# One block for the key/value sums and the last stage, a plain-order subtraction, and a new order of steps

## The diff under test

The two blocks become one. The scratch of the key/value stream moves from Wo to W2, so W2's expert weights are loaded after the stream; the stream's PSUM banks are numbered anew. Steps of pair 0's edge softmax are put between steps of the stream. ScalarE first writes the row of shifts out wide in f16 (`widen`), VectorE subtracts it in place and in plain order, and the exponential reads with a stride and writes c-d order. The bodies of TensorE, ScalarE and VectorE have a new order; the second tile's weighted sums move to the next pair's body. The first lines of the diff only move code.

```diff
-        ek = wo_flat[:, 0:3 * TP].rearrange("p (s n) -> p s n", s=3)
+        ws = W2[:, :, :, :].rearrange("p e k d -> p (e k d)")
+        ek = ws[:, 0:3 * TP].rearrange("p (s n) -> p s n", s=3)
...
+        edge_base = wo_flat[:, CH * T:CH * T + CH * T // 2].bitcast(F16).rearrange("p (d c) -> p d c", c=CH)
...
+                load_front(0)
+                sp.wait_ge(m_copied, 4 + HEADS1)
+                sp.dma_start(W2[:, :, :, :], a["L1_ffn_w2"].rearrange("e (k p) d -> p e k d", p=P))\
+                    .then_inc(load_experts1, 16)
...
             @block.gpsimd
                 gather_h(pool, 0, 0, 0)
                 gather_h(pool, 1, 1, 0)
+                with pool.Fori(1, LAST // 2) as m:
+                    gather_h(pool, m * 2, 0, m)
+                    gather_h(pool, m * 2 + 1, 1, m)
+                gather_h(pool, LAST, 0, LAST // 2)
...
             @block.tensor, body
-                    hidden(j, 0)
-                    hidden(j, 1)
-                    turn_weights(j)
-                    expert_biases(j)
-                    for e in range(EX):
-                        ...
-                        if e == 0 and ahead: turn_max(j + 2, 0)
-                        if e + 2 < EX: hidden(j, e + 2)
-                        if e == 0 and front: mixer(j + 1)
-                        if e == 0 and ahead: shift_row(j + 2, 0)
-                        if e == 3 and ahead: weighted_sums(j + 2, 0, odd); turn_max(j + 2, 1)
-                        if e == 3 and front: turn_x3(j + 1)
-                        if e == 4 and front: logits(j + 1)
-                        if e == 4 and ahead: shift_row(j + 2, 1)
-                        if e == EX - 1 and ahead: weighted_sums(j + 2, 1, odd)
+                    hidden(j, 0); turn_weights(j); hidden(j, 1); expert_biases(j)
+                    if front: weighted_sums(j + 1, 1, 1 - odd)
+                    out_of(0); hidden(j, 2)
+                    if front: mixer(j + 1)
+                    if ahead: turn_max(j + 2, 0)
+                    out_of(1); hidden(j, 3); out_of(2); hidden(j, 4)
+                    if ahead: shift_row(j + 2, 0)
+                    out_of(3); hidden(j, 5); out_of(4); hidden(j, 6)
+                    if front: turn_x3(j + 1)
+                    out_of(5)
+                    if front: logits(j + 1)
+                    hidden(j, 7)
+                    if ahead: turn_max(j + 2, 1)
+                    out_of(6)
+                    if ahead: shift_row(j + 2, 1); weighted_sums(j + 2, 0, odd)
+                    out_of(7)
+                firsts = {13: turn_max, 15: shift_row, 22: turn_max, 24: shift_row}   # steps of the stream
+                    if s == 20:
+                        weighted_sums(0, 0, 0)
...
             @block.scalar
+                def widen(i, u):
+                    t = 2 * i + u
+                    wait(act, c_row, t + 1)
+                    wait(act, c_P, t)
+                    act.copy(edge_base, col(ps[3][:, P:P + T], CH)).then_inc(c_wide, 1)
                 def edge_exp(i, u):
-                    act.activation(edge_p[:, u, :, :], edge_p[:, u, :, :], ACT.Exp,
+                    wait(act, c_agg, t - 1)
+                    act.activation(edge_p[:, u, :, :], edge[:, u, :, :].rearrange("p d c -> p c d"), ACT.Exp,
                 body
-                    copy_weights, gelu 0-3, edge_exp(j + 2, 0), tanh(j + 1), gelu 4-5, normalize_x3(j + 1),
-                    copy_x3(j + 1), gelu 6-7, edge_exp(j + 2, 1), router_exp(j + 1), hand_on(j + 1)
+                    copy_weights, gelu 0-2, tanh(j + 1), gelu 3-4, widen(j + 2, 0), gelu 5, normalize_x3(j + 1),
+                    copy_x3(j + 1), gelu 6, edge_exp(j + 2, 0), router_exp(j + 1), gelu 7, hand_on(j + 1),
+                    widen(j + 2, 1), edge_exp(j + 2, 1)
...
             @block.vector
                 def edge_weights(i, u):
-                    dve.tensor_tensor(edge_p[:, u, :, :], edge[:, u, :, :].rearrange("p d c -> p c d"),
-                                      mid(ps[3][:, P:P + T], CH), ALU.subtract).then_inc(c_P, 1)
+                    wait(dve, c_wide, t + 1)
+                    dve.tensor_tensor(edge[:, u, :, :], edge[:, u, :, :], edge_base, ALU.subtract).then_inc(c_P, 1)
                 body (add_expert(j, e) stands as e)
-                    keep_weights, add_input, one_hot(0), maxima(0), combine, 0, shift(0), ball_norm, 1,
-                    edge_weights(0), ball_scale, 2, one_hot(1), maxima(1), x3, 3, shift(1), 4, router,
-                    edge_weights(1), 5, shares, 6, 7
+                    one_hot(0), keep_weights, add_input, maxima(0), combine, ball_norm, 0, shift(0), 1,
+                    one_hot(1), ball_scale, 2, x3, 3, edge_weights(0), maxima(1), 4, router, shift(1), 5,
+                    shares, edge_weights(1), 6, 7
```

More of the change, by code:

```diff
@@ L1601, in _ @@
                 rows_low(LAST)
+        c_x = again(b_x)
+        c_xT = again(b_xT)
+        c_base = again(b_base)
+        c_idx = again(b_idx)
+        c_rows = [sem("c_rows_gathered_0"), sem("c_rows_gathered_1"), sem("c_rows_gathered_2"),
+                  sem("c_rows_gathered_3")]
+        c_hot = again(b_hot)
+        c_xb = again(b_xb)
+        c_hk = again(b_seg)
+        c_V = again(b_cnt)
+        c_vm = again(b_router)
+        c_vT = again(b_mag)
+        c_chain = again(b_hn)
+        c_dg = again(b_hnTp)
+        c_row = again(b_hnT)
+        c_E = again(b_lin)
+        c_P = again(b_x1)
+        c_agg = again(b_xf)
+        c_se = again(b_norm)
+        c_hc = again(b_nb)
+        c_ss = again(b_u)
+        c_ball = again(b_uTp)
+        c_th = again(b_uT)
+        c_lin = again(b_lg)
+        c_x3 = again(b_zs)
+        c_norm = again(b_w)
+        c_nb = again(b_wE)
+        c_u = again(b_wTp)
+        c_uTp = again(b_wT)
+        c_uT = again(b_bo)
+        c_lg = again(b_A)
+        c_zs = again(b_h1)
+        c_e = again(b_B)
+        c_top = again(b_h2)
+        c_w = again(b_Y)
+        c_w2 = again(b_acc)
+        c_wTp = again(b_x2s)
+        c_wT = again(b_normp)
+        c_b2 = again(b_nbp)
+        c_A = again(b_up)
+        c_g = again(b_x2Tp)
+        c_Y = again(b_x2T)
+        c_acc = again(b_x2Ts)
+        c_out = again(b_hr)
+        c_in = again(b_s1)
+        c_wE = again(b_in)
+        c_wide = again(b_hv)
         i_seen = sem("i_edges_seen")
@@ L1642, in _ @@
             def _(pool):
+                for semaphore in reused:
+                    pool.sem_clear(semaphore)
                 with flagged(pool):
@@ L1785, in gps_kernel @@
[L1785 to L1802, removed]
@@ L1823, in gps_kernel @@
+        k_max, k_run, k_neg, k_old = (ws[:, n:n + 3] for n in (3000, 3003, 3006, 3009))
+        k_inv = ws[:, 3012:3013]
+        x_slots = [h1, h2, uT, uTf, hnT, x2T]
         rows16 = [ring16[:, 0, :, 0:2 * ROW1], ring16[:, 1, :, 0:2 * ROW1]] \
@@ L1870, in pairs_by_two @@
             body(LAST, 0, None, False, True, False)
+        v_flat = v_all[0:T, :]
+        xf1, x4, squared = (v_flat[:, 4650 + n * 2 * D:4650 + (n + 1) * 2 * D].rearrange("p (u d) -> p u d", u=2)
+                            for n in range(3))
         with nc.Block() as block:
@@ L1886, in _, with load_front @@
                     load(p)
-                for w, name in ((W1, "L1_ffn_w1"), (W2, "L1_ffn_w2")):
-                    sp.dma_start(w[:, :, :, :], a[name].rearrange("e (k p) d -> p e k d", p=P))\
-                        .then_inc(load_experts1, 16)
+                sp.dma_start(W1[:, :, :, :], a["L1_ffn_w1"].rearrange("e (k p) d -> p e k d", p=P))\
+                    .then_inc(load_experts1, 16)
+                def load_front(i):
+                    wait(sp, made, 1)
+                    wait(sp, c_xb, i)
+                    sp.dma_start(xin[:, :, :], pair_rows(x2_d, i)).then_inc(c_x, 16)
+                    wait(sp, made, 1)
+                    wait(sp, c_hc, 2 * i)
+                    sp.dma_start(base[:, :, :], pair_rows(hbase_d, i)).then_inc(c_base, 16)
+                    wait(sp, made, 1)
+                    wait(sp, c_lin, i)
+                    sp.dma_start(xT[:, :, :], xn2T_d[:, :, bass.ds(i * TP, TP)]).then_inc(c_xT, 16)
@@ new lines, in store, with body @@
+                def store(p):
+                    wait(sp, made, 1)
+                    wait(sp, c_acc, 2 * EX * (p + 1))
+                    sp.dma_start(pair_rows(out, p), x4).then_inc(c_out, 16)
+                def body(j, front, post, ahead):
+                    if post:
+                        store(j - 1)
+                    if ahead:
+                        load_front(j + 2)
+                load_front(0)
+                sp.wait_ge(m_copied, 4 + HEADS1)
+                sp.dma_start(W2[:, :, :, :], a["L1_ffn_w2"].rearrange("e (k p) d -> p e k d", p=P))\
+                    .then_inc(load_experts1, 16)
@@ L1891, in _ @@
+                load_front(1)
+                pipeline(sp, body)
+                store(LAST)
+                sp.wait_ge(c_out, 16 * PAIRS)
```

(251 more changed lines are left out.)

108 lines of the change are left out of this document (20 added, 88 removed).

## What the kernel has to compute

```python
# graph part: 106250 edges (src, dst)
scores = h_src @ a_s + h_tgt @ a_t
mx = jnp.maximum(jax.ops.segment_max(scores, tgt, num_segments=N), -1000000000.0)
ex = jnp.exp(scores - mx[tgt])
se = jax.ops.segment_sum(ex, tgt, num_segments=N)
agg = jax.ops.segment_sum(h_src * (ex / (se[tgt] + 1e-10))[:, None], tgt, num_segments=N)
...
# linear attention: keys' softmax over all rows, then one 128x128 context
k = jax.nn.softmax(jnp.transpose(qkv[:, :, 1], (0, 2, 1, 3)), axis=2)
context = jnp.einsum('bhld,bhle->bhde', k, v)
...
# experts: 8, the best two of each row weighted
for e in range(E):
    h = jax.nn.gelu(tokens @ w1[e] + b1[e], approximate=False)
    y = h @ w2[e] + b2[e]
    out = out + combine[:, e:e + 1] * y
```

## Baseline

| what | value |
|---|---|
| median of 3 runs | 3574.0 us |
| profiled execution | 3575.47 us |
| its span in the trace | 3573.7 us |
| PE busy (TensorE matmul) | 2979.9 us, 83% |
| PEld busy (TensorE weight load) | 2437.5 us, 68% |
| DVE busy (VectorE) | 2300.4 us, 64% |
| ACT busy (ScalarE) | 1162.2 us, 33% |
| POOL busy (GpSimd) | 1946.9 us, 54% |
| DMA, mean | 103 GB/s |

### Its profile

One profiled execution on the slowest core, in us unless ns is written; L12 is line 12 of the kernel. 1 busy time (PEld: TensorE's weight loads), 2 busy tenths in 40 slices (PEclk: granted clock), 3 DMA queues, 4 the chain that ended last, 5 costly groups with the idle time before them and its releaser, 6 DMA issues. The chain is left out here.

```text
span 3573.7 us, 50002 instructions
## 1 busy us (share of the span) xinstructions
PE 2979.9 (83%) x14436; PEld 2437.5 (68%) x14436; DVE 2300.4 (64%) x6207; ACT 1162.2 (33%) x2220; POOL 1946.9 (54%) x2086
## 2 busy tenths in 40 slices
PE   3898699999999999999996457777777777777878
PEld 2554588888888888888885346666666666666667
DVE  4767656666666666666634367777777777777774
ACT  2553133333333333333332113323333333333332
POOL 1233666666666666666602576666666666666600
PEclk7999799999999999999998678989898989898989
DMA  4345433333333333333303443333333333333300
GB/s 139 94 111 176 132 103 117 109 117 109 118 109 117 109 116 111 113 115 111 117 24 115 146 110 102 102 92 103 92 100 94 102 93 99 95 100 95 98 26 9
DMA packets 234416, 369.75 MB, mean 103 GB/s; under 512 B 49022, under 2 KB 176306, under 8 KB 234287
## 3 DMA queue, kind: packets, MB, share of 16 engines
q0 software_dynamic: 86400, 236.97, 23.8%
q1 hardware_dynamic: 145376, 128.91, 12.1%
q10 hardware_dynamic: 2510, 2.56, 0.2%
HBM read 310.60 MB, written 57.70 MB: 103 GB/s over the span
## 5 line engine op out<-in xcount | busy, mean ns | idle before, releaser
L416 POOL DMA_INDIRECT ring<-xtab,idx x900 | 946.8, 1052 | 270.1 <-issue 270.1
L1346 ACT ACTIVATE h<-ps,bn 128x250 f32<-128x250 f32 x800 | 400.9, 556 | 898.5 <-PE ps L1157 713.4
L1856 POOL DMA_INDIRECT ring<-htab,idx x468 | 462.5, 988 | 145.5 <-issue 145.5
L2150 PE MATMUL ps<-W,h 128*125 128x256 f32 x1600 | 435.6, 421 | 30.6 <-ACT h L2236 27.3
L2150 PEld LDWEIGHTS ps<-W,h 128*125 128x125 f32 x1600 | 327.6, 212 | 100.9 <-issue 45.0
L2133 PE MATMUL ps<-uT,W 128*128 128x250 f32 x1600 | 391.6, 392 | 0.0
L1157 PE MATMUL ps<-h,W 128*128 128x250 f32 x1600 | 372.4, 375 | 18.6 <-ACT h L1346 18.6
L1276 PE MATMUL ps<-Wo,h 128*125 128x256 f32 x1600 | 380.2, 380 | 3.7 <-ACT h L1346 1.2
L1157 PE MATMUL ps<-uT,W 128*128 128x250 f32 x1600 | 379.1, 379 | 1.8 <-ACT h L1346 1.8
L2133 PEld LDWEIGHTS ps<-uT,W 128*128 128x128 f32 x1600 | 317.5, 201 | 41.6
L1157 PEld LDWEIGHTS ps<-h,W 128*128 128x128 f32 x1600 | 300.9, 189 | 59.2 <-issue 25.1
(11 more groups left out here) (375 smaller groups left out, 4700.2 us busy)
## 6 DMA issues: line engine op xcount, KB each, us to landing
ring<-xtab,idx POOLq DMA_INDIRECT x900
ring<-htab,idx POOLq DMA_INDIRECT x468
htab<-hrow SPq DMA_DIRECT2D x25, 252.0 KB
htab<-h SPq DMA_DIRECT2D x25, 252.0 KB
xtab<-Wo SPq DMA_DIRECT2D x25, 250.0 KB
nslow_d<-zeros SPq DMA_DIRECT2D x25, 250.0 KB
base<-nslow_d SPq DMA_DIRECT2D x25, 250.0 KB
xin<-in_x SPq DMA_DIRECT2D x25, 250.0 KB
```

The costliest lines, as they stand in the source:

```text
L416: pool.indirect_dma_start(ring16[:, u, c, 0:2 * D], None, xtab, bass.IndirectOffsetOnAxis(ap=idx[:, u, c:c + 1], axis=0)).then_inc(b_rows[ ...
L1346: act.activation(target[:, m, :], ps[bank][:, m * D:m * D + TP], ACT.Relu, bias=bn[:, layer, 1, 2 * e + m:2 * e + m + 1], scale=bn[:, laye ...
L1856: pool.indirect_dma_start(rows16[slot][:, c, :], None, htab16, bass.IndirectOffsetOnAxis(ap=idx[:, slot, c:c + 1], axis=0)).then_inc(c_row ...
L2150: last = pe.matmul(ps[4 + e % 2][0:T, u * D:u * D + D], src[:, k, u * T:u * T + T], W2[:, e, k, :], start=(k == 0), stop=(k == KD - 1))
```

## Timing with the edit

New time over old: 0.9078, so faster.

The changed kernel takes 3245.68 us (median of 4 runs, 3244.24 to 3246.89) against 3574.45 us in the same comparison: ratio 0.9078, 95% interval 0.9065 to 0.9091, about 329 us less. The profiled execution took 3244.84 us, its span 3243.0 us.

A forecast was written before the change was run, and what follows sets the result against it. The prediction took GpSimd's gathers, about 49 us a pass, to bound the last stage: first expert at 2060, 22 passes of 50 us and three of about 46 us make 3298, plus a little for stalls: 3310 us, range 3255 to 3395.

The forecast's parts named there:

- the ring: Last stage: each pass, 58.1 us before the change, is a circle of waits between engines, with no single engine full.
- The ring of TensorE and VectorE: Last stage: steps placed where TensorE waited and a shorter VectorE subtraction shrink these engines' circle of waits to about 43 us.
- GpSimd becomes the limit: Last stage: 36 gathers at 1.30 us, two index copies and some disturbance make about 49 us a pass.
- GpSimd's wait for a free slot: Last stage: GpSimd waits for weighted sums to free a slot, 11.9 us a pass, counted within the ring.
- The first expert near 2060 us: Start of last stage: first expert matmul moves from 2122 to near 2060, with the first pair inside the key/value stream.
- The sum: Whole kernel: 2060 + 22 passes of 50 us + 3 of about 46 us = 3298, plus a little, 3310 us.
- the last three: End of last stage: three passes without gathers, about 46 us each.
- The 12 us added for unseen stalls: Whole kernel: a little added to 3298 for stalls not seen, giving 3310 us.
- The faster subtraction as one of three gains: Last stage: plain-order f16 subtraction falls from 4.20 to 1.33 us, so VectorE loses about 5.7 us a pass.
- The way to a slower kernel: Last stage: ScalarE's 4.3 us more a pass lies on the ring, nothing hidden, 108 us added, about 3620 us; slower 0.03.

## Afterwards

### Why the prediction fell short

The main cause of the 329 us is the new order of steps. Put alone into the kernel before, it takes 295 us off (3280.7 us). It works by taking waits out of the ring of TensorE, VectorE and ScalarE: with the new order alone TensorE's wait ahead of the transposes of the normalised rows fell from 6.1 to 0.7 us a pass (one pair's run through the body), its wait ahead of the transposes of the edges' maxima from 5.2 to 2.9 us, and the mean pass from 59.8 to 47.6 us. Which of the moved steps carries how much of this no run tells apart. With fewer waits on TensorE its mean granted clock was higher too, 0.959 of the upper of its two levels (1.2 and 2.4 GHz) in the changed kernel, where it was 0.919, and its 14436 matmuls were busy 2907.4 us instead of 2979.9 us; no run separates that share.

GpSimd's wait for the weighted sums to free a slot went from 277.5 us in the kernel before to 37.8 us with the new order alone and 0.2 us in the changed kernel, but it was an effect of the long passes. In the kernel before and with the new order alone no engine waited for a gathered row, and the chain that ended last has no work of GpSimd in it. Only with the merged block on top are the gathers the limit: in the changed kernel VectorE waited 108.0 us for gathered rows, and the chain runs through GpSimd for 29% of the span.

The merged block, laid on top of the new order with the old subtraction, brings another 47 us (3280.7 to 3233.6 us), with the marker of the first pass (ScalarE's copy of the router's weights) moving from 2116.4 to 2068.7 us. The new subtraction takes 12 us of that back (3233.6 to 3245.7 us).

Point by point:

- **The ring of TensorE and VectorE shrinks to about 43 us: right.** The first full passes of the changed kernel are 43.0 and 43.2 us. With half of the gathers left out, 22 passes average 43.9 us, and the time falls by 90 us to 3155.4 us. TensorE is then busy 770.1 of 800 us: the 43 us are its own work.
- **GpSimd becomes the limit, about 49 us a pass: right.** The late passes are 49.2 us, and the chain that ended last lies on the gathers.
- **GpSimd's wait for a free slot as a part of the ring: wrong.** The 11.9 us a pass were there, but nothing waited for what GpSimd then gathered; with the new order alone the passes were 47.6 us, and VectorE, busy 707.8 of 800 us, and TensorE made up the chain.
- **The first expert near 2060 us: right,** 2061.4 us.
- **The sum: wrong, and this is the step that failed.** It charged 50 us to each of 22 passes and 46 us to the last three, with a little on top: 3310 us, in a range from 3255 us, where 3245.7 us was measured. The limiting engine and its pace were right; three terms were too large. It started GpSimd's pace at the first expert, but the gathers had begun at 1931.1 us, 130 us earlier, and the bodies first lived on that lead: five passes took 46.3 + 43.0 + 43.2 + 44.2 + 44.2 = 220.9 us and only the other 17 took 49.2 us. The 22 passes were 1057 us and not 1100 us (43 us: 29 on the first five, and 14 because the others were charged 50 us, above the prediction's own 49). The last three, of which the first still had gathers beside it, were 3243.0 - 3118.5 = 124.5 us and not 138 us (13.5 us), counting from the pass marker at 3126.3 less the 7.8 us by which the first matmul led it in the first pass. The 12 us added for unseen stalls were not there. Those three terms are 68.5 us; the first expert 1.4 us later and the 2.7 us between time and span take 4 us off, which leaves the 64 us of the miss. Counted on the engine that limits, with measured values: gathers begin at 1931.1 us, 50 tiles at 24.5 us end near 3157 us, and 86 us follow, 3243 us in all.
- **The faster subtraction as one of three gains: wrong.** The operation itself fell as told, 4.20 to 1.33 us, and the widening copy took 2.04 us where about 2.17 was told. But the exponential, which reads with a stride in its place, doubled from 2.17 to 4.35 us, which the prediction did not count. In the old order that is on the ring: the new subtraction alone made the kernel before slower by 113 us (3689.1 us). In the new order the gathers limit and VectorE has room: the new subtraction took its busy time from 702.5 to 599.5 of 800 us, and putting the old one back still makes the changed kernel 12 us faster (3233.6 us).
- **The way to a slower kernel: its mechanism was real, and the order hid it.** It was ScalarE's added work, with nothing hidden, at 108 us; the subtraction alone in the old order cost 113 us. That the two figures are close is luck: the 108 us counted the copy alone, and left out the exponential's growth (2 x 2.18 us a pass) and the subtraction's 2 x 2.87 us less. With both, and the copy at its measured 2.04 us, the sum is 2.7 us a pass, where 5.0 us were measured.

### What to carry to other kernels

Once a change moves the limit to another engine, count the stage on that engine from its own first instruction to its last, and add what follows; passes of the other engines run faster as long as its lead lasts. Look for the waits between the engines that are on the chain (here TensorE's, ahead of the transposes): a new order of steps can be worth more than any faster instruction. Of a long wait on another engine, ask first whether anyone waits for what that engine does next; behind GpSimd's 277.5 us nobody did. Moving a strided access from one engine to another moves its cost too, so time the operation that inherits it.

### What the runs showed of the hardware

A f16 exponential of 2250 elements a partition took 2170 ns with plain reads and 4353 ns when it read with a step of 18 elements (36 bytes). The Trainium skill, "SBUF — State Buffer", section "Door 1: The DMA port swizzle", says that accesses that go to a new 16-byte line each time pay a penalty; the doubling agrees with that.

Gathers that begin while VectorE combines two f16 tensors from SBUF take longer. Timeline of the kernel after, GpSimd and VectorE:

```profile
2949.63 0.95 POOL L1861 DMA_INDIRECT ring<-htab,idx  x1 [0.30 <-issue]
2950.33 1.32 DVE L2288 TENSOR_TENSOR hot<-kT_all,relw 128x2250 f16<-128x2250 f16 x1
2950.88 1.58 POOL L1861 DMA_INDIRECT ring<-htab,idx  x1 [0.30 <-issue]
2952.77 0.95 POOL L1861 DMA_INDIRECT ring<-htab,idx  x1 [0.30 <-issue]
...
2960.53 1.32 DVE L2320 TENSOR_TENSOR hot<-hot,Wo 128x2250 f16<-128x2250 f16 x1
2960.67 2.04 POOL L1861 DMA_INDIRECT kT_all<-htab,idx  x1 [0.15 <-issue]
```

A gather of 0.95 us becomes 1.58 and 2.04 us beside such an operation. Over the whole last stage, 42 gathers of the changed kernel began during the new subtraction, and 31 of them took more than 1.0 us (mean of the 42: 1.59 us). With the old subtraction put back, whose second input lies in PSUM, 153 gathers began during it, and one took more than 1.0 us (mean 0.96 us). The Trainium skill, "SBUF — State Buffer", section "Who interferes with whom", says that a VectorE instruction with two SBUF inputs contends with a GpSimd instruction that reads SBUF, and infers that the writing of descriptors is not hit by it; the rows agree with the first and show that gathers, taken whole, are held up; which part of a gather is held they do not tell. The new subtraction is one more such operation per tile. This fits the 17 us less of GpSimd's work with the old subtraction. It is not the whole account: the gathers that overlap the new subtraction took 27 us above 0.946 us each, but the 900 gathers together only 9.3 us more than with the old one, as other such operations met other gathers.
